# Normalisation on GpSimd as add and mult in place of subtract and mult, in a fused two-layer graph-attention kernel

**Profiler page.** The page is one execution under the profiler, slowest core; times in us unless marked ns, Lnnn a source line. Parts: engine busy times, 40 slices in busy tenths (PEclk is TensorE's granted clock), DMA queues, the critical chain, the costliest instruction groups (busy, mean ns, idle before and its releaser), DMA issues.

```text
span 119.0 us, 2567 instructions; the slowest of 8 cores (115.4 to 119.0 us)
## 1 busy us (share of the span) xinstructions
PE 102.8 (86%) x724; PEld 90.3 (76%) x724; DVE 85.7 (72%) x347; ACT 81.6 (69%) x231; POOL 67.3 (57%) x91
## 2 busy tenths in 40 slices
PE   5816998979979999999999999899979969588860
PEld 2303996769968999989997999799959859286440
DVE  5318256773797997289666699696978897989942
ACT  4051023894567999879989998844968982749960
POOL 6091079498331989544735897996640783902350
PEclk9998559996799999999999999999999999999999
DMA  2999987930000000000000000000000002000132
GB/s 64 205 246 301 289 194 235 338 122 0 0 0 3 6 0 3 0 6 3 0 0 0 6 0 0 0 3 0 8 0 0 0 0 88 6 3 0 44 134 89
DMA packets 6864, 7.12 MB, mean 60 GB/s; under 512 B 577, under 2 KB 6337, under 8 KB 6850
## 3 DMA queue, kind: packets, MB, share of 16 engines
q1 hardware_dynamic: 6850, 6.96, 20.6%
HBM read 5.91 MB, written 1.05 MB: 58 GB/s over the span
## 4 chain that ended last, share of the span: by engine, by line
PE 40%; DVE 12%; POOL 11%; issue 8%; ACT 6%; POOLq 0%; DVEq 0%; ACTq 0%
PE bank L986 10%; PE bank L962 7%; PE bank L1075 7%; POOL xn_d L414 6%; PE bank L992 5%; PE bank L1009 4%; ACT s_b L526 3%; DVE maskT L758 2%; PE bank L1056 2%; POOL rstd_d L402 2%; PE bank L1127 2%; DVE p_d L879 2%; PE bank L979 1%; DVE s_d L714 1%; ACT s_d L557 1%
## 5 line engine op out<-in xcount | busy, mean ns | idle before, releaser
L430 POOL TENSOR_SCALAR s_b<-s_b,inv_b 128x256 f32<-128x256 f32 x32 | 15.3, 496 | 5.3 <-DVE inv_b L795 5.3
L1075 PE MATMUL bank<-pT_b,xl 128*128 128x128 f32 x128 | 16.5, 281 | 0.0
L526 ACT ACTIVATE s_b<-s_b,min_b 128x256 f32<-128x256 f32 x32 | 15.9, 508 | 0.0
L1075 PEld LDWEIGHTS bank<-pT_b,xl 128*128 128x128 f32 x128 | 15.7, 198 | 0.1
L418 POOL TENSOR_TENSOR h1T_lo<-h1T,h1T_hi 128x512 fp32r<-128x512 f32 x8 | 10.2, 1287 | 8.9 <-DVE h1T L806 8.9
L714 DVE CUSTOM_DVE_ANT_0 s_b<-bank,maskT 128x256 f32<-128x256 f32 x32 | 11.9, 420 | 1.1 <-ACT bank L538 1.0
L501 ACT ACTIVATE pT_b<-bank 128x512 f32<-128x512 f32 x16 | 9.2, 601 | 3.1 <-PE bank L962 3.1
L538 ACT ACTIVATE bank<-bank 128x512 f32<-128x512 f32 x20 | 10.6, 590 | 0.6 <-PE bank L1056 0.5
L414 POOL TENSOR_SCALAR xn_d<-y,mv_d,rstd_d 128x256 f32<-128x256 f32 x8 | 10.4, 1305 | 0.4
L962 PE MATMUL bank<-ident,s_b 128*128 128x128 f32 x64 | 9.7, 283 | 0.9 <-POOL s_b L430 0.9
L986 PE MATMUL bank<-w_hi,hT_hi_a 128*128 128x256 f32 (+1 forms) x32 | 10.3, 338 | 0.0
(11 more groups left out here) (143 smaller groups left out, 308.8 us busy)
## 6 DMA issues: line engine op xcount, KB each, us to landing
x_in<-in_x SPq DMA_DIRECT2D x4, 256.0 KB, 7.1
adjT<-in_adj_turned SPq DMA_DIRECT2D x4, 256.0 KB, 9.2
adj_d<-in_adj SPq DMA_DIRECT2D x4, 256.0 KB, 8.2
out_x<-u_d SPq DMA_DIRECT2D x8, 128.0 KB, 1.7
s_b<-in_w SPq DMA_DIRECT2D x1, 512.0 KB, 5.7
s_b<-in_w_turned SPq DMA_DIRECT2D x1, 512.0 KB, 8.1
u_b<-in_w_turned SPq DMA_DIRECT2D x1, 512.0 KB, 8.7
h1T<-in_w SPq DMA_DIRECT2D x1, 512.0 KB, 9.3
```

What stands on the lines that cost most here:

```text
L430: last = nc.gpsimd.tensor_scalar(s[:, n, h, :], s[:, n, h, :], inv_b[b % 2][:, n, h:h + 1], 1.0, ALU.mult, ALU.mult)
L526: last = nc.scalar.activation(dst[:, i, :], src[:, i, :], ACT.Exp, bias=bias[:, i:i + 1], scale=-1.0, accum_out=sums[:, i:i + 1])
L1075: last = nc.tensor.matmul(to, xl[b % 2][:, k, h * F:(h + 1) * F], pT_b[b % 2][:, n, h, k, :], start=(k == 0), stop=(k == KC - 1))
```

**Starting point.**

- time, median of 3 runs (lowest to highest): 120.85 us (119.47 to 121.28)
- profiled execution, its own time: 120.75 us
- profiled execution, span of the slowest core: 119.0 us
- PE (TensorE matmul) busy: 102.8 us, 86%
- DVE (VectorE) busy: 85.7 us, 72%
- ACT (ScalarE) busy: 81.6 us, 69%
- POOL (GpSimd) busy: 67.3 us, 57%
- spans of the 8 cores: 115.4 to 119.0 us

**Reference program.**

```python
def _layernorm(x, axis=-1, eps=1e-05):
    m = jnp.mean(x, axis=axis, keepdims=True)
    v = jnp.var(x, axis=axis, keepdims=True)
    return (x - m) / jnp.sqrt(v + eps)
...
    h = jnp.maximum(_layernorm(x, axis=-1), 0.0)
    x = x + _L0_gnn_ref(adj, h, ...)   # gat_layer with 4 heads of 128, elu, gat_layer with 1 head of 256
    h = jnp.maximum(_layernorm(x, axis=-1), 0.0)
    x = x + _L1_gnn_ref(h, adj, ...)   # 1 head, softmax, entries below the 16th largest set to 0, elu
```

**Modification.**

`normalise` adds a negative mean and multiplies, where it subtracted the mean and multiplied. VectorE makes the negative mean in a new buffer `less` in the step `veps`, one operation more for each graph and layer norm. The waits of `aggr` and `veps` follow the buffers that are now read. The lists of all engines but the store queue's are drawn up anew, and with them the PSUM banks; of the lists GpSimd's is shown in full. In the new lists the steps c of graph 3 and d of graph 0 are closer together: the second layer norm of graph 0 comes earlier, those of graphs 1, 2 and 3 come one behind the other near the end.

```diff
--- before.py
+++ after.py
@@ -33,70 +33,70 @@
...
     "pool": """
-        rstd_a.0 xn_a0.0 xn_a1.0 rstd_a.1 xn_a0.1 xn_a1.1 rstd_a.2 xn_a0.2 xn_a1.2 rstd_a.3 xn_a0.3 norm_bA0.0
-        norm_bA1.0 norm_bB0.0 norm_bB1.0 w2_lo h1_lo0.0 h1_lo1.0 xn_a1.3 norm_bA0.1 norm_bA1.1 norm_bB0.1
-        norm_bB1.1 xb_c.0 w3_lo h1_lo0.1 h1_lo1.1 norm_bA0.2 norm_bB0.2 norm_bA1.2 norm_bB1.2 h1_lo0.2 xb_c.1
-        norm_bA0.3 norm_bA1.3 norm_bB0.3 norm_bB1.3 rstd_d.0 xn_d0.0 xn_d1.0 h1_lo1.2 xb_c.2 xb_c.3 h1_lo0.3
-        h1_lo1.3 rstd_d.1 xn_d0.1 xn_d1.1 rstd_d.2 xn_d0.2 xn_d1.2 add_d0.0 add_d1.0 rstd_d.3 xn_d0.3 xn_d1.3
-        add_d0.1 add_d1.1 add_d0.2 add_d1.2
+        rstd_a.0 xn_a0.0 xn_a1.0 rstd_a.1 xn_a0.1 xn_a1.1 rstd_a.2 xn_a0.2 rstd_a.3 xn_a1.2 xn_a0.3 xn_a1.3
+        w2_lo norm_bA0.0 norm_bA1.0 norm_bB0.0 norm_bB1.0 norm_bA0.1 h1_lo0.0 h1_lo1.0 norm_bB0.1 norm_bA1.1
+        w3_lo norm_bB1.1 xb_c.0 xb_c.1 xb_c.2 xb_c.3 h1_lo0.1 h1_lo1.1 norm_bA0.2 norm_bA1.2 norm_bB0.2
+        norm_bB1.2 rstd_d.0 xn_d0.0 xn_d1.0 norm_bA0.3 norm_bA1.3 norm_bB0.3 h1_lo0.2 h1_lo1.2 norm_bB1.3
+        h1_lo0.3 h1_lo1.3 rstd_d.1 xn_d0.1 xn_d1.1 add_d0.0 rstd_d.2 add_d1.0 xn_d0.2 xn_d1.2 rstd_d.3 xn_d0.3
+        xn_d1.3 add_d0.1 add_d1.1 add_d0.2 add_d1.2
     """,
...
@@ -195,6 +195,7 @@
 
         bn_a, mv_a = ring("bn_a", 2, [P, NC, 6]), ring("mv_a", 2, [P, NC, 2])
         veps_a, rstd_a = ring("veps_a", 2, [P, NC]), ring("rstd_a", 2, [P, NC])
+        less_a = ring("less_a", 2, [P, NC])
         xn_a = ring("xn_a", 2, [P, NC, D])
         hT_hi_a, hT_lo_a = ring("hT_hi_a", 2, [P, NC, KC, P], F32R), ring("hT_lo_a", 2, [P, NC, KC, P], F32R)
         maskT = ring("maskT", NB, [P, NC, N], BF16)
@@ -224,6 +225,7 @@
 
         bn_d, mv_d = ring("bn_d", 2, [P, NC, 6]), ring("mv_d", 2, [P, NC, 2])
         veps_d, rstd_d = ring("veps_d", 2, [P, NC]), ring("rstd_d", 2, [P, NC])
+        less_d = ring("less_d", 2, [P, NC])
         xn_d = ring("xn_d", 2, [P, NC, D])
         hT_hi_d, hT_lo_d = ring("hT_hi_d", 2, [P, NC, KC, P], F32R), ring("hT_lo_d", 2, [P, NC, KC, P], F32R)
         mask_d = ring("mask_d", NB, [P, NC, N], BF16)
@@ -407,12 +409,12 @@
             def rstd_d_step(b):
                 inverse_spread(b, veps_d, rstd_d, veps_d_done, xn_d_done, rstd_d_done)
 
-            def normalise(b, n, dst, src, mv, scale, scale_done, turned, done):
+            def normalise(b, n, dst, src, less, scale, scale_done, turned, done):
 
                 pool.wait_ge(scale_done, whole(b))
                 wait(pool, turned, half(b, n, 2))
-                nc.gpsimd.tensor_scalar(dst[b % 2][:, n, :], src[:, n, :], mv[b % 2][:, n, 0:1],
-                                        scale[b % 2][:, n:n + 1], ALU.subtract, ALU.mult).then_inc(done, 1)
+                nc.gpsimd.tensor_scalar(dst[b % 2][:, n, :], src[:, n, :], less[b % 2][:, n:n + 1],
+                                        scale[b % 2][:, n:n + 1], ALU.add, ALU.mult).then_inc(done, 1)
 
             def low(dst, full, hi, done):
                 nc.gpsimd.tensor_tensor(dst, full, hi.bitcast(F32), ALU.subtract).then_inc(done, 1)
@@ -420,7 +422,7 @@
             def xn_a_step(b, n):
                 if n == 0:
                     pool.wait_ge(in_x[b], 16)
-                normalise(b, n, xn_a, x_in[b], mv_a, rstd_a, rstd_a_done, xnT_a_mm, xn_a_done)
+                normalise(b, n, xn_a, x_in[b], less_a, rstd_a, rstd_a_done, xnT_a_mm, xn_a_done)
 
             def norm_b(b, n, i):
 
@@ -445,7 +447,7 @@
                 last.then_inc(xb_c_done, 1)
 
             def xn_d_step(b, n):
-                normalise(b, n, xn_d, y[b % 3], mv_d, rstd_d, rstd_d_done, xnT_d_mm, xn_d_done)
+                normalise(b, n, xn_d, y[b % 3], less_d, rstd_d, rstd_d_done, xnT_d_mm, xn_d_done)
 
             def add_d_step(b, n):
 
@@ -729,17 +731,19 @@
                 wait(dve, wh_mm, half(b, n, 2))
                 low_of(b, n, "xnT_d", hT_lo_d, hT_hi_d, hT_hi_d_done, hT_lo_d_done)
 
-            def spread(b, mv, veps, mv_done, read, done):
+            def spread(b, mv, veps, less, mv_done, read, less_read, done):
 
                 dve.wait_ge(mv_done, whole(b))
                 wait(dve, read, whole(b, 2))
+                wait(dve, less_read, half(b, 1, 2))
+                nc.vector.tensor_scalar(less[b % 2][:], mv[b % 2][:, :, 0], -1.0, None, ALU.mult)
                 nc.vector.tensor_scalar(veps[b % 2][:], mv[b % 2][:, :, 1], EPS, None, ALU.add).then_inc(done, 1)
 
             def veps_a_step(b):
-                spread(b, mv_a, veps_a, mv_a_done, rstd_a_done, veps_a_done)
+                spread(b, mv_a, veps_a, less_a, mv_a_done, rstd_a_done, xn_a_done, veps_a_done)
 
             def veps_d_step(b):
-                spread(b, mv_d, veps_d, mv_d_done, rstd_d_done, veps_d_done)
+                spread(b, mv_d, veps_d, less_d, mv_d_done, rstd_d_done, xn_d_done, veps_d_done)
 
             def bn_a_step(b):
                 dve.wait_ge(in_x[b], 16)
@@ -749,7 +753,7 @@
                 last.then_inc(bn_a_done, 1)
 
             def aggr_a_step(b):
-                aggregate(b, bn_a, mv_a, (bn_a_done, whole(b)), (xn_a_done, half(b, 1, 2)), mv_a_done)
+                aggregate(b, bn_a, mv_a, (bn_a_done, whole(b)), (veps_a_done, whole(b, 2)), mv_a_done)
 
             def maskT_step(b):
 
@@ -834,7 +838,7 @@
                 nc.vector.bn_stats(bn_d[b % 2][:, n, :], y[b % 3][:, n, :]).then_inc(bn_d_done, 1)
 
             def aggr_d_step(b):
-                aggregate(b, bn_d, mv_d, (bn_d_done, half(b, 1)), (xn_d_done, half(b, 1, 2)), mv_d_done)
+                aggregate(b, bn_d, mv_d, (bn_d_done, half(b, 1)), (veps_d_done, whole(b, 2)), mv_d_done)
 
             def mask_d_step(b):
```

More of the change, by code:

```diff
@@ L35 @@
     "pe": """
[L36 to L50, removed]
@@ L51 @@
-        xnT_d1.3@0 whH0.3@2 whL0.3 whH1.3@6 r_d.3@1 whL1.3 pT_d1.1@5 pT_d0.2@3 o_d1.1@0 pT_d1.2@4 o_d0.2@7
-        o_d1.2@1 pT_d0.3@5 pT_d1.3@3 o_d0.3@0 o_d1.3@4
+        warmA@0 xnT_a0.0@0 xnT_a1.0@1 b1@2 wa1@3 xnT_a0.1@4 xnT_a1.1@5 xlHB0.0@6 xlLB0.0 xlHB1.0@7 xlLB1.0
+        xlHA0.0@0 termsT_a.0@1 xlHA1.0@3 xlLA0.0 xlLA1.0 t_b.0@2,6,1,7 xlHB0.1@4 xlHB1.1@0 xlLB0.1 warmB@3 wa2@3
+        xlHA0.1@5 xlLA0.1 xnT_a0.2@2 xnT_a1.2@6 xnT_a0.3@1 xlLB1.1 wa3@7 xlHA1.1@5 xlLA1.1 xlHA0.2@3
+        termsT_a.1@2 pT_bB0.0@4 pT_bA0.0@0 xlLA0.2 pT_bA1.0@6 xlHB0.2@2 xlLB0.2 t_b.1@5,7,0,4 pT_bB1.0@6
@@ new lines @@
+        o_bA0.0@1 o_bB0.0 o_bA1.0@6 o_bB1.0 xlHB1.2@5 xlLB1.2 xnT_a1.3@7 w2_sums@0 pT_bA0.1@4 xl_cH0.0@1
+        xl_cH1.0@0 xl_cL0.0 xl_cL1.0 xlHB0.3@6 xlLB0.3 termsT_c.0@7 pT_bB0.1@2 xlHB1.3@4 termsT_a.2@5 pT_bA1.1@1
+        t_c.0@3 o_bA0.1@0 o_bB0.1 pT_bB1.1@7 t_b.2@2,5,1,3 xlLB1.3 xlHA1.2@7 xlLA1.2 o_bA1.1@0 o_bB1.1 xlHA0.3@2
+        xlLA0.3 xl_cH0.1@5 pT_c0.0@1 pT_c1.0@3 termsT_a.3@7 xlHA1.3@2 xlLA1.3 o_c0.0@1 t_b.3@0,3,2,7 o_c1.0@6
+        xl_cL0.1 pT_bA0.2@1 pT_bA1.2@4 xl_cH1.1@6 xl_cL1.1 pT_bB0.2@1 pT_bB1.2@4 o_bA0.2@0 xnT_d0.0@3 o_bA1.2@1
@@ new lines @@
+        xnT_d1.0@4 o_bB0.2 whH0.0@3 whL0.0 termsT_c.1@2 o_bB1.2 whH1.0@7 whL1.0 r_d.0@4 t_c.1@3 pT_bB0.3@2
+        pT_bA0.3@5 pT_bA1.3@6 xl_cH0.2@0 xl_cL0.2 o_bA0.3@1 o_bB0.3 xl_cH1.2@2 xl_cL1.2 pT_bB1.3@3 pT_c0.1@5
+        o_bA1.3@4 o_bB1.3 termsT_c.2@7 xl_cH0.3@6 xl_cL0.3 t_c.2@3 o_c0.1@0 xl_cH1.3@1 xl_cL1.3 pT_c1.1@2
+        pT_c0.2@7 pT_c1.2@5 pT_d0.0@4 termsT_c.3@3 o_c1.1@2 pT_d1.0@0 t_c.3@7 o_d0.0@5 o_c0.2@3 o_c1.2@4
+        pT_c0.3@6 pT_c1.3@2 o_d1.0@0 xnT_d0.1@1 xnT_d1.1@7 o_c0.3@3 o_c1.3@4 whH0.1@5 whL0.1 r_d.1@6 xnT_d0.2@2
@@ L53 @@
+        whH1.1@0 xnT_d1.2@1 whL1.1 whH0.2@7 whL0.2 whH1.2@3 whL1.2 r_d.2@4 xnT_d0.3@2 xnT_d1.3@1 whH0.3@6
+        whH1.3@5 whL0.3 whL1.3 r_d.3@0 pT_d0.1@4 pT_d1.1@2 o_d0.1@1 o_d1.1@7 pT_d0.2@3 pT_d1.2@4 o_d0.2@2
+        o_d1.2@0 pT_d0.3@1 pT_d1.3@3 o_d0.3@6 o_d1.3@4
     """,
     "dve": """
-        setup_dve bn_a.0 aggr_a.0 veps_a.0 bn_a.1 aggr_a.1 hT_lo_a0.0 hT_lo_a1.0 w1_lo bn_a.2 wa1_lo veps_a.1
-        aggr_a.2 veps_a.2 bn_a.3 parts_a0.0 parts_a1.0 xl_outB0.0 xl_outA0.0 negT.0 xl_outB1.0 hT_lo_a0.1
@@ L57 @@
[L57 to L71, removed]
@@ L72 @@
-        hT_lo_d0.3 rest_d1.2 hT_lo_d1.3 target_d0.3 top16_d0.2 top16_d1.2 kept_d1.1 target_d1.3 kept_d0.2 e_d0.3
-        e_d1.3 kept_d1.2 elu_d0.1 top8_d0.3 top8_d1.3 rest_d0.3 rest_d1.3 top16_d0.3 elu_d1.1 kept_d0.3
-        top16_d1.3 kept_d1.3 elu_d0.2 elu_d1.2 elu_d0.3 add_d0.3 elu_d1.3 add_d1.3
+        setup_dve bn_a.0 aggr_a.0 veps_a.0 w1_lo bn_a.1 aggr_a.1 veps_a.1 hT_lo_a0.0 hT_lo_a1.0 wa1_lo bn_a.2
+        bn_a.3 aggr_a.2 parts_a0.0 xl_outB0.0 parts_a1.0 aggr_a.3 negT.0 veps_a.2 xl_outB1.0 hT_lo_a0.1
@@ new lines @@
+        xl_outA0.0 negT.1 veps_a.3 xl_outA1.0 e_bA0.0 hT_lo_a1.1 e_bB0.0 e_bA1.0 parts_a0.1 e_bB1.0 inv_bA0.0
+        inv_bA1.0 xl_outA0.1 wa2_lo inv_bB0.0 hT_lo_a0.2 parts_a1.1 xl_outB0.1 xl_outB1.1 hT_lo_a1.2 inv_bB1.0
+        wa3_lo xl_outA1.1 hT_lo_a0.3 negT.2 e_bA0.1 parts_a0.2 e_bB0.1 e_bA1.1 e_bB1.1 inv_bA0.1 h1_b0.0 h1_b1.0
```

(33 more changed lines are left out.)

**After the run.** New time over old: 0.958, so faster.

The kernel after takes 115.47 us (median of 4 runs, 114.89 to 115.73) against 121.06 us for the kernel before on the same chip (4 runs, 119.47 to 121.64). The ratio is 0.958, with a 95% interval of 0.953 to 0.963: 5.6 us faster. The profiled execution took 115.58 us, and its slowest core spans 113.8 us, where it was 119.0 us. In some executions of a kernel one die is slower than the other; ratios leave those runs out, so a ratio can rest on fewer runs than the median beside it.

The account below looks back on a forecast made before the run. A latency chain of waits bounds the tail, with GpSimd's normalisation on it: 4.7 + 0.74 us saved, taken as 5.4, less 0.4, leaves 5.0; 3.6 counted on, 120.85 - 3.6 = 117.2 us, range 114.5 to 121.0.

Parts of the forecast that it names:

- The form of the instruction: GpSimd's normalisation of each 128x256 half: if add runs like mult (496 ns against 1.22 us), about 0.74 us less per half.
- The rival: GpSimd's normalisation: two operands per partition cost, not subtract, so add changes nothing; about 122 us; slower by over 2%: 0.11.
- The sum on the chain: Chain of waits: second layer norm 4.7 us, first 0.74 us, less 0.4 us for three small VectorE operations: 5.0 us.
- the discount of 1.4 us: End of the kernel: not all of the 5.0 us freed on the chain arrives; 3.6 us counted on.
- its two reasons: Before 84 us TensorE is nearly always busy; other VectorE and ScalarE work takes over part of the freed chain; unsized singly.
- The step that missed: Whole kernel: redrawn orders decide how much of 5.0 us reaches the end; 3.6 us counted on, 120.85 to 117.2 us.
- The other side: Whole kernel: no gain from add, small operations stay, orders drawn for short halves; about 122 us; slower by over 2%: 0.11.
- The strongest way to a slower kernel, 122 us: GpSimd's normalisation: second operand per partition costs, add changes nothing, small operations and new orders remain; slower by over 2%: 0.11.

**Why the prediction was right in direction and short in size.**

**Main cause.** The kernel went from 121.06 to 115.47 us, ratio 0.958 (0.953 to 0.963), because GpSimd's instruction that normalises a 128x256 half is more than twice as fast with add and mult as with subtract and mult: 1.22 us became 0.56 us. With this one word of the old kernel changed (the mean is then added, so the output differs), and nothing else, it took 115.49 us. On each core that took 3.9 us off the stretch from the first attention scores of graph 0 to the end, 95.8 to 91.9 us. The rest of the gain, 1.5 to 2.5 us on three of eight cores and so on the slowest, is that no core falls to half the TensorE clock a second time near 28 us.

**The form of the instruction.** The prediction took the time of mult and mult on the same shape, 496 ns, for the new form, and expected 0.74 us less for each half (its own two figures, 1.22 and 0.496 us, give 0.72 us). It is 0.67 us (1222 or 1223 ns to 554 or 558 ns, medians). The rival, that a second operand per partition costs, not the operation, is refuted: with add in place of subtract on the very same operands the first layer norm's halves took 558 ns. The Trainium skill, GPSIMD Engine Reference, section 4.1, calls GpSimd roughly line-rate where an operation has one input and about twice as slow as VectorE where it has two. By that rule the one-tensor normalisation should be cheaper per element than a two-tensor subtract. In this case the add form agrees (558 ns for 256 elements, against 1287 ns for 512 in the two-tensor subtract `h1_lo`, so 2.2 against 2.5 ns per element), and the subtract form does not (1223 ns, 4.8 ns per element); the measurement decides.

**The sum on the chain.** The prediction counted 4.7 us for the second layer norm and 0.74 us for the first, less 0.4 us for the small VectorE operations, 5.0 us, and let 3.6 us reach the end. Cores without a second fall of the clock show 3.6 us: in the old orders with the add form they went from 95.8 to 92.2 us. The add form in the second layer norm alone gave them 3.1 us; the first gave about 0.5 us, and the small operations cost 0.3 us. That the number is met so closely is in part luck, as the discount of 1.4 us was worked out from no row. Of its two reasons one holds. With the short form TensorE stood in the chain without a break from 27.7 to 96.4 us, so not all of the sum could come out. The other, that work on VectorE and ScalarE takes over, does not: in the one-word kernel VectorE has 5% of the chain and ScalarE 1%, where they had 12% and 6%, and TensorE went from 40% to 64%.

**The step that missed** is a term that the prediction left out: it says nothing of TensorE's clock, and let the redrawn orders decide only how much of the 5.0 us is kept. The forecast was 117.2 us, inside its range but 1.7 us above the measured time. As to the work, the orders do little: with them and the old subtract form each core took 95.3 to 95.9 us behind the first scores, as before, and with the add form 91.8 us where the old orders took 92.2 us. But that subtract kernel took 118.47 us against 120.95 us, since the clock stayed at its full level near 28 us on all eight cores. The kernel before lost it there on three of eight for 3.4 us, and these three took 1.5 to 2.5 us longer. The time is that of the slowest core, so one such core can set it.

**The other side.** The strongest way to a slower kernel, 122 us, needed the second operand as the cost and fell with it. That the new orders, drawn for short halves, would be worse for long ones did not come about either: 118.47 us is below the kernel before.

**What the new orders are worth.** They are one way to hold the clock, and not the only one. The add form with its small operation in the old orders took 118.45 us (ratio 0.981 to the kernel before, a ratio from one run), with four of eight profiled cores falling a second time. The same kernel with four products of zeros on TensorE, ahead of the wait for the first normalised attention half, took 115.13 us (ratio 0.961) with none. The products cost each core 0.4 us and made the kernel faster by 2.4 us by the ratios, 3.3 us by the medians. In the kernel before, with subtract, the same products took the early fall from all eight cores, but gained only 0.9 us in the median (ratio 0.995, 0.990 to 1.000): one profiled core fell at 101.6 us instead, right behind a wait for a half normalised with subtract. Whether the short normalisation is what removes such a late fall was not tested by itself.

**What to carry to other kernels.**

Time an elementwise GpSimd instruction with each of its operations on the same shape, as here subtract cost 1223 ns where add cost 556 ns, and a negation of 256 values on VectorE, 0.17 us, is all it takes to change between them. Where a chain of short steps over several engines sets the tail, not all that is saved on one link comes out: here 3.6 of the 5.0 us read from the chain did, and TensorE stood in the chain in its place. Read the granted clock of each core by stretches before pricing a reordering: cut all cores at one common event, and what is work and what is clock separate, here to within 0.6 us on the cores of one execution; a stretch of tiny matmuls followed by a wait is the first place to look, and a few products of zeros there are a cheap test.

**What the runs showed of the hardware.**

- GpSimd's two-operation instruction over 128x256 float32: medians of 1222 to 1227 ns for subtract and mult and of 553 to 558 ns for add and mult, both with two operands per partition; 478 to 484 ns for mult and mult with one operand per partition and a constant. Its two-tensor subtract shows no such penalty: 1287 ns for 512 columns, 2.5 ns per column, against 752 ns for 256 columns of a two-tensor add, 2.9 ns per column.
- TensorE's granted clock fell from 1.00 to 0.50 for 3.4 us on some cores and not on others of the same execution, with the same instructions ahead: 16 products of two columns in 1.84 us, then 0.85 us idle. With 0.22 us idle it still fell on four of eight cores; with the idle time filled by 1.0 us of products, or with other products ahead of any idle time in the new orders, it fell there on none of eight, in two different kernels each. The Trainium skill, TensorE: Matmul & The Clock Gate, Part 1, describes a gate that halves the clock of an engine that has been idle and lifts it once it is busy. The two levels agree with the trace; but here the clock fell although TensorE had at no point near it been idle for more than 0.85 us, or 0.91 us ahead of the late fall at 101.6 us.
- What stays open: the one-word kernel had 0.15 us idle there and fell on no core, in the profile nor, by mean clocks of 0.948 and more, in its other three runs; the kernel with the small VectorE operation had 0.22 us idle and fell on four cores. Whether 0.07 us decides that, or the moment at which each core arrives there, wasn't separated. Open too is the stretch ahead of the first attention scores: their start on the slowest profiled core lies between 20.5 and 22.3 us from kernel to kernel, with no order by the form of the normalisation (20.7 us before, 22.0 us after, 22.3 us with the one word changed), and this comes on top of what is told here.
